# A graph network kernel whose preparation does its steps in another order

## The diff under test

The fill of `sums` leaves GpSimd in `prepare` and is done by VectorE at the start of `edge_messages`. VectorE waits for GpSimd's constants (`made`, 13) only where it first uses them, and no longer ahead of the ids. The comparison of neighbouring ids (`fell`, `falls`) comes straight after the bucket comparisons. The layer norm of a chunk is split into `measure` and `finish`; chunk 0 comes behind the group rows and no longer ahead of the histogram's sum, `row_f` is computed between the chunks, and ScalarE copies the group buckets after its first chunk and no longer after its third.

```diff
--- before.py
+++ after.py
@@ -198,7 +198,6 @@
             pool.wait_ge(made, 11)
             pool.tensor_copy(t.place[:, :], t.place_i[:, :]).then_inc(made, 1)
             pool.tensor_copy(start_f[:, :], start_i[:, :]).then_inc(made, 1)
-            pool.memset(t.sums[:, :, :], 0.0)
             pool.wait_ge(rows_at, 1)
             gather_ids(pool, t, raw, (src, dst), raw_in)
             pool.wait_ge(rows_ready, 1)
@@ -207,13 +206,12 @@
 
         @block.tensor
         def _(pe):
-            pe.wait_ge(made, 13)
-
             for b in range(NT):
                 pe.wait_ge(hot_made, b + 2)
                 last = nc.tensor.matmul(ps_hot[0:NT, 0:EC], pick[:, NT - 1 - b:2 * NT - 1 - b], hot[:, b, :],
                                         start=(b == 0), stop=(b == NT - 1))
             last.then_inc(histogram, 1)
+            pe.wait_ge(made, 13)
             pe.wait_ge(groups_ready, 1)
             nc.tensor.matmul(ps[:, 0:1], t.before[0:NT, :], groups, start=True, stop=True).then_inc(ends_set, 1)
 
@@ -247,7 +245,7 @@
                     last = nc.scalar.activation(hs[:, n, :], xs[:, n, :], ACT.Relu, bias=nmr[:, n:n + 1],
                                                 scale=rstd[:, n:n + 1])
                 last.then_inc(h_ready, 1)
-                if c == 2:
+                if c == 0:
                     act.wait_ge(rows_set, 1)
                     nc.scalar.copy(t.group_bucket[:, :], ps_row[:, 0, 0:NG]).then_inc(bucket_set, 1)
                     nc.scalar.copy(t.group_bucket_i[:, :], ps_row[:, 0, 0:NG])
@@ -258,7 +256,7 @@
             link = Link(dve, chain)
             v = nc.vector
 
-            def normalize(c):
+            def measure(c):
                 at = slice(c * XC, (c + 1) * XC)
                 dve.wait_ge(x_in[c], LAND)
                 for n in range(c * XC, (c + 1) * XC):
@@ -269,8 +267,10 @@
                 link(last)
                 link(v.tensor_scalar(var[:, at], mv[:, at, 1], EPS, None, ALU.add))
                 v.reciprocal(nmr[:, at], var[:, at]).then_inc(var_ready, 1)
+
+            def finish(c):
+                at = slice(c * XC, (c + 1) * XC)
                 dve.wait_ge(std_ready, c + 1)
-
                 v.scalar_tensor_tensor(out=nmr[:, at], in0=mv[:, at, 0], scalar=-1.0, in1=rstd[:, at],
                                        op0=ALU.mult, op1=ALU.mult).then_inc(norm_ready, 1)
 
@@ -278,7 +278,6 @@
             dve.wait_ge(hot_made, 1)
             link(v.memset(pick[:, NT - 1:NT], 1.0))
             dve.wait_ge(ids_in, 16)
-            dve.wait_ge(made, 13)
 
             link(v.tensor_copy(t.dst_f[:, :], t.dst_i[:, :]))
             link(v.tensor_scalar(bucket[:, :], t.dst_f[:, :], -float(P // 2), 1.0 / P, ALU.add, ALU.mult))
@@ -286,13 +285,16 @@
             link(v.tensor_scalar(bucket_h[:, :], bucket[:, :], MAGIC, None, ALU.subtract))
             for b in range(NT):
                 v.tensor_scalar(hot[:, b, :], bucket_h[:, :], float(b), None, ALU.is_equal).then_inc(hot_made, 1)
-            normalize(0)
+            dve.wait_ge(next_in, 32)
+            link(v.tensor_tensor(fell[:, :], after[:, :], here[:, :], ALU.is_lt))
+            v.tensor_reduce(falls[:, :], fell[:, :], AX.X, ALU.add).then_inc(falls_ready, 1)
             dve.wait_ge(histogram, 1)
             link(v.tensor_reduce(tot, ps_hot[0:NT, 0:EC], AX.X, ALU.add))
             link(v.tensor_scalar(groups, tot, GRP / 2 - 0.5, 1.0 / GRP, ALU.add, ALU.mult))
             link(v.tensor_scalar(groups, groups, MAGIC, None, ALU.add))
             v.tensor_scalar(groups, groups, MAGIC, None, ALU.subtract).then_inc(groups_ready, 1)
             dve.wait_ge(ends_set, 1)
+            dve.wait_ge(made, 13)
             link(v.tensor_tensor(end, ps[0:NT, 0:1], groups, ALU.add))
             link(v.scalar_tensor_tensor(out=room, in0=groups, scalar=-float(GRP), in1=tot, op0=ALU.mult, op1=ALU.add))
 
@@ -303,18 +305,20 @@
             link(v.tensor_tensor(at, at, ps_start[0:IDW, 0:IDC], ALU.add))
             link(v.tensor_scalar(at, at, float(N_EDGES - GRP), None, ALU.min))
             v.tensor_copy(t.row_at[0:IDW, :], at).then_inc(rows_at, 1)
-            normalize(1)
-            dve.wait_ge(next_in, 32)
-            link(v.tensor_tensor(fell[:, :], after[:, :], here[:, :], ALU.is_lt))
-            v.tensor_reduce(falls[:, :], fell[:, :], AX.X, ALU.add).then_inc(falls_ready, 1)
-            normalize(2)
-            normalize(3)
-            normalize(4)
+            measure(0)
+            measure(1)
+            finish(0)
             dve.wait_ge(rows_set, 1)
             v.tensor_copy(t.unsorted[:, :], ps_row[:, 1, NG:NG + 1]).then_inc(order_known, 1)
             link(v.scalar_tensor_tensor(out=row_f[:, 0, :], in0=t.cols_all[:, 0:NG], scalar=float(GRP), in1=ps_row[:, 1, 0:NG],
                                         op0=ALU.mult, op1=ALU.add))
             v.tensor_scalar(row_f[:, 1, :], row_f[:, 0, :], float(N_EDGES - GRP), None, ALU.min).then_inc(rows_ready, 1)
+            finish(1)
+            for c in range(2, CHUNKS):
+                measure(c)
+                if c > 2:
+                    finish(c - 1)
+            finish(CHUNKS - 1)
             dve.wait_ge(rows_ready, 1)
             link(v.tensor_tensor(t.group_first[:, :], row_f[:, 0, :], row_f[:, 1, :], ALU.subtract))
             link(v.tensor_scalar(t.group_first[:, :], t.group_first[:, :], t.place[:, 0:1], FAR, ALU.is_gt, ALU.mult))
@@ -696,6 +700,7 @@
             link = Link(dve, chain)
             v = nc.vector
             link(v.memset(msg_hi[:, :, :, D:D + 1], MSG_SCALE))
+            link(v.memset(t.sums[:, :, :], 0.0))
 
             def add(g, windows, buckets):
                 for j in windows:
```

## The program it belongs to

```python
edge_index = jnp.stack([src, dst])
h = jnp.maximum(_layernorm(x, axis=-1), 0.0)
x = x + _L0_gnn_ref(h, edge_index, edge_attr_64, ...)
h = jnp.maximum(_layernorm(x, axis=-1), 0.0)
x = x + _L1_gnn_ref(h, src, dst, ...)

# _L0_gnn_ref
gate = jax.nn.sigmoid(jax.nn.silu(rbf @ W1 + b1) @ W2 + b2)
msg = gate * h[src]
aggr = jax.ops.segment_sum(msg, dst, num_segments=h.shape[0])
upd = jax.nn.silu(jnp.concatenate([h, aggr], axis=-1) @ U1 + c1) @ U2 + c2
return h + upd
```

## Where the time went without the edit

| what | before |
|---|---|
| median of three runs | 1826.84 us |
| the profiled execution, its own time | 1825.7 us |
| its span in the profile | 1823.6 us |
| TensorE busy, share of the span | 1720.7 us, 94% |
| VectorE busy, share of the span | 920.1 us, 50% |
| issue of the load of `dst_i`, start | 0.77 us |
| first wide constant of GpSimd (L182), start | 10.23 us |
| last vector instruction of `prepare`, end | 52.35 us |
| first instruction of `edge_messages` on VectorE, start | 54.40 us |
| TensorE busy from 80 to 690 us | all of it |

### One profiled run, no edit

How to read it: one execution, slowest core, us unless ns; L and a number is a source line. 1 busy time by engine, 2 the same in 40 slices (tenths; PEclk the granted TensorE clock), 3 DMA queues, 4 the chain that set the end, 5 groups by cost and what they waited for, 6 DMA issues and landing times. The chain is left out here.

```text
span 1823.6 us, 31157 instructions
## 1 busy us (share of the span) xinstructions
PE 1720.7 (94%) x8958; PEld 1087.0 (60%) x8958; DVE 920.1 (50%) x1847; ACT 900.1 (49%) x1802; POOL 588.2 (32%) x524
## 2 busy tenths in 40 slices
PE   2699999999999998897899999999999999999977
PEld 1477777777777776775566654444444444444444
DVE  6377777777777778555666652222222222221111
ACT  2488888888888885455566652222222222220010
POOL 3577777777777774523000000000000000000000
PEclk8699999999999998999899999999999999999989
DMA  6444444444444442001000000000000000000002
GB/s 156 113 113 112 113 113 112 114 112 113 113 112 114 112 114 63 15 23 45 4 1 1 1 1 0 1 1 1 1 0 1 1 1 1 1 0 1 1 7 70
DMA packets 102207, 90.21 MB, mean 49 GB/s; under 512 B 72757, under 2 KB 87802, under 8 KB 102120
## 3 DMA queue, kind: packets, MB, share of 16 engines
q0 software_dynamic: 22304, 58.80, 11.3%
q1 hardware_dynamic: 78952, 29.46, 6.6%
q10 hardware_dynamic: 874, 0.95, 0.2%
HBM read 79.55 MB, written 10.03 MB: 49 GB/s over the span
## 5 line engine op out<-in xcount | busy, mean ns | idle before, releaser
L1140 PE MATMUL ps_term<-term,counts 125*128 125x512 f16 x3750 | 880.8, 382 | 0.0
L1140 PEld LDWEIGHTS ps_term<-term,counts 125*128 125x128 fp8e4 x3750 | 367.8, 98 | 444.2 <-issue 2.5
L587 POOL DMA_INDIRECT hg<-h_nodes,src_of x440 | 502.3, 1142 | 146.7 <-issue 133.5
L612 PE MATMUL psG<-w,hid 128*128 128x256 f32 x1760 | 428.2, 386 | 0.0
L612 PEld LDWEIGHTS psG<-w,hid 128*128 128x128 f32 x1760 | 317.8, 190 | 72.3 <-ACT psG L657 34.5
L1239 DVE SCALAR_TENSOR_TENSOR val<-ps_term,inv_deg,low_sum 125x256 f32<-125x256 f32 x150 | 72.5, 483 | 501.3 <-ACT low_sum L1192 501.3
L1192 ACT ACTIVATE low_sum<-ps_term,inv_deg 125x256 f32<-125x256 f32 x150 | 71.0, 473 | 392.2 <-PE ps_term L1140 392.2
L706 DVE TENSOR_TENSOR sums<-sums,psA 125x257 f32 x440 | 184.8, 420 | 47.9 <-DVE sums L706 46.5
L733 DVE SCALAR_TENSOR_TENSOR msg<-gate,hg 128x1024 f32<-128x1024 f32 x110 | 134.8, 1225 | 88.7 <-ACT gate L688 88.7
L1150 PE MATMUL ps_count<-hot_key,hot_part 128*128 128x125 f16 x625 | 168.6, 277 | 8.1 <-DVE hot_key L1231 6.9
L688 ACT ACTIVATE gate<-psG 128x512 f32<-128x512 f32 x220 | 131.2, 596 | 48.2 <-PE psG L612 48.2
(11 more groups left out here) (221 smaller groups left out, 1299.7 us busy)
## 6 DMA issues: line engine op xcount, KB each, us to landing
attr_tile<-in_edge_attr SPq DMA_DIRECT2D x440, 32.0 KB
hg<-h_nodes,src_of POOLq DMA_INDIRECT x440, 2.9
x<-in_x SPq DMA_DIRECT2D x5, 560.0 KB
h_nodes<-h SPq DMA_DIRECT2D x5, 560.0 KB
out<-x SPq DMA_DIRECT2D x5, 560.0 KB
y_nodes<-acc SPq DMA_DIRECT2D x12, 224.0 KB
u<-in_L_gnn_U SPq DMA_DIRECT2D x1, 512.0 KB
x<-in_x SPq DMA_DIRECT2D x5, 65.0 KB
```

What stands on the lines that cost most here:

```text
L587: pool.indirect_dma_start(out=hg[:, n % DEEP, j % NW, :], out_offset=None, in_=h_dram[:, :], in_offset=bass.IndirectOffsetOnAxis(ap=t.src_ ...
L612: last = nc.tensor.matmul(psG[:, j, :], hid[:, g.slot, j % 2, m, j // 2 * WIN:(j // 2 + 1) * WIN], w2[:, m, :], start=False, stop=(j % 2 = ...
L1140: return nc.tensor.matmul(ps[b % SL][:, 0:2 * D], pe_at, term[n][:, k, :], start=(k == 0), stop=(k == NT - 1))
```

## Forecast, written ahead of the run

The prediction took the preparation in the first 54 us as setting the gain, with unbroken TensorE work behind it; ids 13 us earlier, partly lost before ScalarE's and VectorE's ends, give 5.5 to 6.5 us off: 1821 us, range 1814 to 1826.

## Measured

The kernel needs nearly the same time, 0.40% less.

The changed kernel takes 1819.21 us (median of eight runs, 1815.06 to 1822.13); the kernel before took 1826.88 us beside it (eight runs, 1823.01 to 1829.7). The ratio is 0.9960, with a 95% interval of 0.9946 to 0.9975: 4.6 to 9.9 us off, 7.7 by the medians.

What follows compares the result with a forecast made beforehand.

Steps and rivals of the forecast that it cites:

- The strongest rival, the fill's move: Start of the kernel: moving the fill of `sums` to VectorE carries the whole gain, 8 us; no chance given.
- Behind the first 54 us TensorE is busy without a gap: After the preparation: nothing there is touched, so the gain is the shift of the point where the preparation ends.
- The comparisons begin 13 us earlier, the group rows come near 19.5 us: Id chain: ids land at 5.5 us, cast takes 0.6, comparisons begin near 6 not 19.2, group rows 19.5 not 32.6.
- The new order puts the first relu at about 25 us, and not all of the 13 us arrives: Layer norm: chunk 0 lies behind the group rows; two chunks' statistics at 2.6 us each and one finish come first.
- From there ScalarE sets the pace, 18.5 us, and the last relu ends near 43.5: Preparation on ScalarE: five relus of 2.57 us, copies, square roots, handovers and one wait; last relu ended at 49.1 before.
- VectorE's id steps end near 46 us: End of the preparation: VectorE's last finish near 41 us, id steps behind it end about 46, before 52.35.
- So 5.5 to 6.5 us come off: Whole kernel: the gain from the earlier end of the preparation, 5.5 to 6.5 us.
- The fill on VectorE fits into the idle time ahead of the first message: Edge loop start: the fill of `sums`, some 6 us, fits into 25.20 us of idle time and costs nothing.
- The way to the other side: Edge loop start: the fill delays GpSimd's first gathers by all its length, losing more than was won: 1829 us.

## Review

### Why the prediction was right, and where it was off

**The main cause of the measured outcome is the early start of the id chain.** "Opens" stands for the first instruction of ScalarE in the edge loop, in the profiled execution. The change lets VectorE begin when the ids land, at 5.11 us, and not behind GpSimd's constants and beside GpSimd's fill, where VectorE's first instruction on them, the cast, ended at 19.17 us and not at 5.49. With only the wait for the constants put back into the changed kernel, the edge loop opened at 54.80 us and the kernel took 1826.25 us, a ratio of 1.0010 (0.9997 to 1.0024): all of the gain was gone. With only that wait moved, in the kernel before, the loop opened at 47.75 us instead of 54.30 and the ratio was 0.9955 (0.9939 to 0.9971), the whole change's 0.9960 within the intervals.

The table has the openings of the traces by the three parts of the change. The order is that of layer norm, neighbour comparison and ScalarE's copies. Each entry is one profiled execution, and GpSimd's first wide constant alone starts up to 0.9 us apart in them (9.96 to 10.86 us).

| VectorE starts | fill done by | old order | new order |
|---|---|---|---|
| behind the constants | GpSimd | 54.30 (before) | not run |
| behind the constants | VectorE | 49.77 | 54.80 |
| when the ids land | GpSimd | 47.75 | 50.84 |
| when the ids land | VectorE | 47.76 | 46.39 (the change) |

The parts do not add up. In the new order the early start is worth 8.41 us of opening. In the old order it is worth 6.55 us, but with the fill already moved only 2.01 us. There it also takes the cast out of the fill's way, which the fill's move does too, and a wait for x, told below, caps what both bring.

**The strongest rival, the fill's move, is a second and smaller cause whose worth hangs on what stands beside it.** Alone, in the kernel before, it moved the opening by 4.53 us (ratio 0.9982, 0.9969 to 0.9994). Put back into the changed kernel it cost 4.45 us of opening (ratio 0.9985 against the kernel before, 0.9976 to 0.9994). With the early start in the old order it was worth 0.01 us, 47.75 against 47.76. Where it counts, the mechanism is the same: a wide cast or scalar operation of VectorE that starts during GpSimd's fill ends 0.24 us after it. The cast of 0.38 us took 5.48, a 25 x 440 comparison of 0.43 us took 4.17; scalar operations on one element per partition (0.14 us) and the layer norm's statistics (1.73 us, 1.72 elsewhere) were not held. One on five elements was: beside a cast of GpSimd that ended at 30.00 us, it took 0.55 us in the changed kernel and not 0.17. The fill itself was not held, 5.45 us beside the cast and 5.45 without. The Trainium skill, page "SBUF — State Buffer", section "Who interferes with whom", says that a cast or tensor-scalar instruction of VectorE in one of its two-port modes contends with GpSimd for a shared pair of ports, that the later one fully blocks, and that an instruction with one input outside these modes does not. By that rule the fill holds the cast and the comparison and not the statistics; the traces agree, with the numbers just given.

The steps of the prediction one by one:

- *Behind the first 54 us TensorE is busy without a gap.* Not so up to the first message: of the 20.58 us from the opening to the first gate matmuls it worked 9.77 us in the kernel before, the rest went almost all into three waits for the loads of edge attributes (5.37, 4.00 and 1.40 us). The error did no harm, as these waits moved with the opening: the same stretch took 20.63 us after the change.
- *The comparisons begin 13 us earlier, the group rows come near 19.5 us.* Measured 13.67 and 18.50. The landing of the ids, put at 5.5 us, was 5.1, and the cast alone, put at 0.6, took 0.38, as the scalar operation of the same size behind it did already in the kernel before. Right, somewhat too low in gain.
- *The new order puts the first relu at about 25 us, and not all of the 13 us arrives.* Measured 23.64 us. Right in mechanism: the group rows gained 14.08 us, the edge loop 7.91. The new order leaves ScalarE without work until the first two chunks' statistics are taken behind the group rows.
- *From there ScalarE sets the pace, 18.5 us, and the last relu ends near 43.5.* Measured 17.57 us (23.64 to 41.21). This term was put 0.9 us too long: square root and handover, put at 0.5 us five times, took 0.33 us where nothing else lay between, and lie only four times between five chunks of relus. Together with the start, 1.4 us early, it is the mis-sized part of the sum: the relus end 7.88 us earlier and not 5.6.
- *VectorE's id steps end near 46 us.* Measured 43.18. It does not matter: in all eight traces the loop opens 5.17 to 5.21 us after the end of the last relu, while the distance from VectorE's last instruction is 1.92 to 1.95 us in the old order and 3.21 to 3.22 in the new one. Those 5.2 us hold the store of the last chunk, for whose landing SyncE's queue waits 3.0 us, and the closing of the block.
- *So 5.5 to 6.5 us come off.* Measured 7.91 us at the opening, 8.55 at the first message and 7.7 by the medians, at 1819.21 us against 1821 forecast, inside the range of 1814 to 1826. The sum was 1.4 to 2.4 us short at the opening, by the two terms above; the 0.64 us from there to the first message, sixteen matmuls of the first turn that took 4.15 us and not 4.84 as the granted clock rose from 0.50 to 1.00 some 1.3 us sooner after the opening, stood in no term. It looks like chance and not like the change: over eight traces with the same edge loop work these matmuls took 4.08 to 5.29 us.
- *The fill on VectorE fits into the idle time ahead of the first message.* It runs from 47.95 to 53.36 us, and VectorE is idle for 17.71 us ahead of the first message at 71.84. Right.
- *The way to the other side: the fill holds GpSimd's first gathers, as fill and cast held each other.* It did not, and in the kernel before only the cast was held, not the fill. The gathers beside it take 0.95 us and start 1.25 to 1.26 us apart, as they do behind it (0.95 and 1.25). The same section of the Trainium skill says that an instruction of VectorE with at most one input outside the two-port modes does not contend with GpSimd; the trace agrees, with these rows.

**What the prediction did not see is what the new order is for.** It counted the order as a pure loss. With ids that start late the order does lose: with the wait put back, the loop opened 5.03 us later in the new order (54.80) than in the old one (49.77), the fill moved in both. With the early start the new order opens 1.37 us sooner, 46.39 against 47.76, because the old order asks for the first chunk of x at 11.2 us and that lands at 17.5: VectorE stood idle for 6.40 us. The times of the two do not differ (0.9959 in the old order, 0.9960 in the new), so this gain rests on one trace of each. Loading that chunk ahead of two loads of neighbouring ids removed the wait, and the old order then opened at 42.33 us and took 1812.55 us (ratio 0.9926, 0.9911 to 0.9941), better than the change. So the change's order works around a load that could have come earlier.

### What to carry to other kernels

An engine's gain is passed on only as far as the next thing that it waits for: after moving a start by 13 us, look up what each following step now needs, and when its load lands. A wait put at the head of an instruction stream for constants that are first used far below costs the whole stream; put it at the first use. And do not let GpSimd fill a large tensor beside wide casts or scalar operations of VectorE that lie on the path: put the fill where VectorE is idle.

### What the runs showed of the hardware

- GpSimd is held in the other direction too. Its first wide constant, 0.55 us when VectorE is idle, took 1.38 us in the changed kernel, started at 10.46 and ended at 11.84, while VectorE made its f16 comparisons until 11.38 us. In all five traces with the early start it took between 0.83 and 1.91 us and ended 0.46 us after the last of the 25 comparisons, wherever it had started.
- The place of a load in a queue moved its landing by more than its size suggests. With two loads of 207.5 KB ahead of it the first 625 KB of x landed at about 17.5 us; put ahead of them, before 11.85. At the some 240 GB/s that the trace shows in this stretch the two loads are 1.8 us of transfer. The Trainium skill, page "DMA: Bandwidth & Descriptors", section "Why a DMA increments its semaphore by 16 and not by 1", says that a copy is spread over at most 16 of the DMA engines, by the largest number that divides the slowest dimension of both its sides, and that a copy on a hardware queue, as these are in the profile (hardware_dynamic), goes to the lowest-numbered ones. By that rule, and as an estimate from that page, the two loads with 114 partitions lie on six engines and the ids with 125 on five, so that the copy of 112 rows of x, over sixteen, would wait for the busiest of them. No run here shows which engines carried what.
- The first fill of `sums` on VectorE stands in each of the five traces that have it with 5.41 us and, ahead of it, 1.41 us of idle time that nothing released; in the changed kernel GpSimd began its first gather meanwhile (47.09 to 48.09 us). What holds it there was not tried, as it lies in idle time.
